# Twelve steps instead of three in a turn of an edge loop that three engines share

### Which function is being tuned?

```python
x_src = x[src]; x_dst = x[dst]
msg = logmap(x_src, x_dst, c)
msg = msg * edge_weight[:, None]
agg = jax.ops.segment_sum(msg, dst, num_segments=N)
...
def mobius_add(x, y, c):
    x2, y2 = (_sqnorm(x), _sqnorm(y))
    xy = jnp.sum(x * y, axis=-1, keepdims=True)
    num = (1.0 + 2.0 * c * xy + c * y2) * x + (1.0 - c * x2) * y
    den = 1.0 + 2.0 * c * xy + c * c * x2 * y2
    return num / jnp.maximum(den, MIN_NORM)
def logmap(p, base, c):
    sub = mobius_add(-base, p, c)
    sn = _norm(sub)
    sc = jnp.sqrt(c)
    return 2.0 / (sc * _lam(base, c)) * _artanh(sc * sn) * sub / sn
```

### What does the change do?

A turn of the loop in edge_steps holds 12 steps instead of three, on each of the three engines. The loop has 4 turns (steps 1 to 48) instead of 19 (steps 1 to 57), and steps 49 to 61 are written out, 13 of them instead of four. What each step does, its order, its buffers and its semaphores stay; the counts of signals in a turn are adapted. The loops of SyncE and GpSimd stay as they are.

```diff
-TURNS0 = (NH - 4) // 3
+LAP0 = 4
+TURNS0 = (NH - 4) // (3 * LAP0)
...
     with engine.Fori(0, TURNS0) as it:
         for c, per in counts:
             c.enter(it, per)
-        for u in range(1, 4):
-            body(it * 3 + u, u % 3, lambda k, u=u: it + (u + k) // 3, 4)
+        for u in range(1, 3 * LAP0 + 1):
+            body(it * (3 * LAP0) + u, u % 3, lambda k, u=u: it * LAP0 + (u + k) // 3, 4)
     for c, per in counts:
         c.leave(TURNS0, per)
-    for n in range(1 + 3 * TURNS0, NH):
+    for n in range(1 + 3 * LAP0 * TURNS0, NH):
         body(n, n % 3, lambda k, n=n: (n + k) // 3, NH - 1 - n)
...
-            edge_steps(act, edges0, (asked, 3))
+            edge_steps(act, edges0, (asked, 3 * LAP0))
...
-            edge_steps(dve, edges0, (own, 3 * STEPS0), (asked, 3))
+            edge_steps(dve, edges0, (own, 3 * LAP0 * STEPS0), (asked, 3 * LAP0))
```

### What did one profiled run look like?

How to read it: one execution, slowest core, us unless ns; L and a number is a source line. 1 busy time by engine, 2 the same in 40 slices (tenths; PEclk the granted TensorE clock), 3 DMA queues, 4 the chain that set the end, 5 groups by cost and what they waited for, 6 DMA issues and landing times.

```text
span 3085.8 us, 44812 instructions
## 1 busy us (share of the span) xinstructions
PE 1719.9 (56%) x9332; PEld 1237.9 (40%) x9333; DVE 2115.0 (69%) x8007; ACT 878.7 (28%) x2898; POOL 1679.8 (54%) x1576
## 2 busy tenths in 40 slices
PE   1110066676666666141288951677777777774382
PEld 0000044554554544130165530555555555553351
DVE  5888578878888867868722252877877877888342
ACT  0000053433443433111122100344345344442110
POOL 0000456555555545888877776666656656650234
PEclk8555588888888878565587865888888888886596
DMA  3000223333333267300000003333223223762153
GB/s 83 10 0 1 66 74 81 77 81 79 78 81 79 76 70 70 98 2 2 2 3 2 3 3 83 89 79 80 78 76 83 77 75 81 79 73 56 31 172 115
DMA packets 164179, 188.81 MB, mean 61 GB/s; under 512 B 89142, under 2 KB 130592, under 8 KB 163961
## 3 DMA queue, kind: packets, MB, share of 16 engines
q0 software_dynamic: 66816, 141.22, 22.8%
q1 hardware_dynamic: 83702, 31.43, 4.2%
q10 hardware_dynamic: 13444, 13.93, 1.4%
HBM read 156.49 MB, written 28.88 MB: 60 GB/s over the span
## 4 chain that ended last, share of the span: by engine, by line
DVE 39%; PE 25%; issue 21%; DVEq 5%; DMA 4%; POOL 3%; ACT 2%; SPq 2%; POOLq 0%; ACTq 0%
PE bank L694 6%; DVE work L1568 5%; PE bank L730 3%; PE bank L875 3%; DVE work L1547 2%; PE bank L838 2%; DVE acc_all L1578 2%; DVE work L1291 2%; SPq L373 1%; POOL work L574 1%; DVE bank L1423 1%; DVE work L1423 1%; DVE work L1502 1%; PE bank L965 1%; PE bank L908 1%
## 5 line engine op out<-in xcount | busy, mean ns | idle before, releaser
L574 POOL DMA_INDIRECT work<-table_gnn,work x496 | 501.5, 1011 | 723.3 <-DMA table_gnn<-rows 344.2
L559 POOL DMA_INDIRECT edges_by_src<-stage_pay,stage_pos x400 | 537.5, 1344 | 122.0 <-issue 115.6
L1568 DVE TENSOR_REDUCE work<-bank 125x4 f32<-125x512 f32 x496 | 305.4, 684 | 123.6 <-PE bank L778 123.6
L730 PE MATMUL bank<-work 128*125 128x257 f32 x992 | 304.6, 474 | 101.0 <-DVE work L1502 101.0
L1033 ACT ACTIVATE work<-bank 128x1 f32<-128x1 f32 (+5 forms) x675 | 162.3, 280 | 599.0 <-PE bank L758 199.6
L713 PE MATMUL bank<-acc_all,work 125*128 x992 | 224.5, 325 | 139.2 <-DVE work L1423 129.9
L730 PEld LDWEIGHTS bank<-work 128*125 128x125 f32 x992 | 231.9, 240 | 173.8 <-DVE work L1502 126.0
L598 POOL DMA_INDIRECT rows<-table_gnn,work x176 | 191.1, 1086 | 132.5 <-PE bank L694 65.6
L598 POOL DMA_INDIRECT tmp_all<-table_gnn,work x160 | 181.3, 1133 | 98.5 <-issue 50.0
L1423 DVE CUSTOM_DVE_ANT_0 bank<-work,bank 128x256 f32<-128x256 f32 x496 | 211.8, 427 | 28.0 <-ACT work L1033 17.4
L598 POOL DMA_INDIRECT work<-table_gnn,work x160 | 179.4, 1122 | 92.9 <-PE bank L694 48.6
(11 more groups left out here) (469 smaller groups left out, 4145.3 us busy)
## 6 DMA issues: line engine op xcount, KB each, us to landing
work<-table_gnn,work POOLq DMA_INDIRECT x656
x_by_expert<-work ACTq DMA_DIRECT2D x1, 7168.0 KB, 24.9
tmp_all<-x_by_expert SPq DMA_DIRECT2D x14, 512.0 KB, 5.0
y_by_expert<-work SPq DMA_DIRECT2D x14, 512.0 KB, 3.2
edges_by_src<-stage_pay,stage_pos POOLq DMA_INDIRECT x400, 2.6
table_gnn<-rows ACTq DMA_DIRECT2D x1, 3295.9 KB
table_gnn<-rows ACTq DMA_DIRECT2D x1, 3137.2 KB
x_rows<-in_x_dram SPq DMA_DIRECT2D x1, 3125.0 KB
```

Of the source, the lines that this page charges most:

```text
L559: pool.indirect_dma_start(out=buckets[which], out_offset=bass.IndirectOffsetOnAxis(ap=stage_pos[par][:, c:c + 1], axis=0), in_=stage_pay[p ...
L574: pool.indirect_dma_start(out=far0[slot][:, j, 0:S0], out_offset=None, in_=table0, in_offset=bass.IndirectOffsetOnAxis(ap=ebuf0[slot].bitc ...
L730: mm = pe.matmul(bank[6 + k][0:BN, 0:S0], hot_w[:, j, :], far0[slot][:, j, 0:S0], start=(jj == 0), stop=(jj == SUB - 1))
L1568: dve.tensor_reduce(tile_max[slot % 2][:, j, :], bank[(slot * T1 + j) % 3][0:BN, :].rearrange("p (h e) -> p h e", h=H), AX.X, ALU.max).the ...
```

### How fast was the old version?

| what | value |
|---|---|
| median of three executions | 3091.78 us |
| the profiled execution: its own time / its span | 3087.6 us / 3085.8 us |
| VectorE busy, of the span | 2115.0 us (69%) |
| TensorE matmul busy, of the span | 1719.9 us (56%) |
| GpSimd busy, of the span | 1679.8 us (54%) |
| ScalarE busy, of the span | 878.7 us (28%) |
| first to last product of L1502 (the first edge phase) | 405.0 to 1254.5 us |
| the chain that ended last: by engine | DVE 39%, PE 25%, issue 21% |

### What was predicted before the run?

The prediction took VectorE to set the pace in the first edge phase. Removing 15 of 19 jumps at about 1.85 us a turn gives 28 us, so 3092 - 28 = 3064 us, with a range of 3048 to 3081 us.

### Faster or slower?

New time over old: 0.995, so faster.

The change made the kernel faster by about half of the 28 us that were forecast; the median lies 2.4 us inside the slow end of the stated range (3048 to 3081 us). Fifteen executions of each on the same chips gave medians of 3078.58 us after the change (3067.74 to 3083.64) and 3093.29 us before it (3084.05 to 3100.62), 14.7 us less; the ratio is 0.995 with a 95% interval of 0.9939 to 0.9962. The profiled execution after the change has a span of 3076.5 us, against 3085.8 us before.

What follows compares the result with a forecast made beforehand.

Steps and rivals of the forecast that it cites:

- the idle time of VectorE at the end of each loop turn: First edge phase: VectorE idles at each jump back, 18 pauses of 2.33 us, 42.0 us together; the change removes 15 jumps.
- The fear that the longer stream of instructions might be fetched with new pauses: First edge phase: about 1 us of fetch pause in each of 61 later steps, about 3125 us; slower by over 0.3%: 0.06.
- the conversion of 15 pauses into time: First edge phase: about 1.85 us a turn comes back from the removed jumps, 28 us in all.
- the lower sum: First edge phase: least gain, 15 x 1.46 = 22 us, since pauses let TensorE and ScalarE get ahead.
- the phases behind: After the first edge phase: they start about 28 us earlier and should keep their lengths, as GpSimd's scatter follows the last gather.
- The ceiling of 35 us: First edge phase: the most the change could gain, 15 removed jumps x 2.33 us = 35 us.
- a milder rival of the forecast: First edge phase: a few fetch pauses and a hidden wait for TensorE or an edge load, near 3080 us; no separate chance.
- TensorE's sums waited for VectorE in 61 of 62 steps: First edge phase: sums waited for VectorE's weighted matrix, gathers for those sums, read as VectorE setting the pace.
- The spacing of the gathers: First edge phase: the step across a turn's end lasts 14.62 us, the one before 13.16 us, a difference of 1.46 us.

### Why the forecast had the sign right and the size double

**What was right.** The forecast took the idle time of VectorE at the end of each loop turn for the price of the jump, and it was that. In steps 4 to 50 the pauses went from 15 (31.2 us) to 3 (7.0 us) when twelve steps went into a turn instead of three. Only a turn that jumps back has one: the last turn, behind which the program goes straight on, ends without a pause. The fear that the longer stream of instructions might be fetched with new pauses did not come true: after the change VectorE waited at the start of a step for "issue" only three times from step 4 to step 50, each time at a turn's end. The Trainium skill, page "Runtime: NRT & Kernel Launch", section "Instruction fetch mechanics", says that a taken branch to a target outside the two pages of instructions that are held forces a fetch of the target's page before execution goes on. The trace agrees as far as it goes, with 2.1 us at each jump and nothing where no jump is; that the time is a fetch, and that the target lay outside, no run here shows. The page "Advanced Engine Details and Errata", section "Control Flow Timing", gives about 108 ns for a compare-and-branch; here the pause was twenty times that, and the measurement decides: by the page's figure the branch itself would be the small part of it.

**What was wrong.** The forecast was that 3092 us less 28 us would leave 3064 us, within 3048 to 3081 us. The step that failed was the conversion of 15 pauses into time: 1.85 us of each was to come back, 28 us, with 22 us as the lower sum. Measured, 12 pauses of together 24.2 us went in steps 4 to 50, and that stretch became shorter by 1.4 us (mean of two traces of each kernel), or 0.1 us a pause. The whole kernel gained 14.7 us in the medians, and 10.3 us as the mean of two traced pairs. Most of it came from later steps and phases. The forecast priced the two jumps there like the others, and expected the phases behind to keep their lengths. That the median of 3078.58 us fell into the range is in good part luck. The ceiling of 35 us was a little high too: its 2.33 us a pause is a mean over 18 pauses with two of 4.2 and 4.4 us in late steps, where edge records are waited for as well; in steps 4 to 50 a pause was 2.1 us. Nearest to what happened came a milder rival of the forecast, that a wait which the jump had hidden would come out and leave the time near 3080 us. It named TensorE or an edge load; it was the gathered rows.

**The main cause.** VectorE was not alone in setting the pace. With three buffers for the gathered rows, TensorE's sums of a step release the gathers whose rows VectorE needs two steps later, and after the change this ring takes 27.3 us for two steps in about half of the stretch: 0.7 us to the first sum, 6.3 us of sums, 0.8 us to the first gather, 10.0 us of gathers, 1.9 us of landing and 7.5 us on VectorE. That is 13.6 us a step. Before the change VectorE's own path, 12.68 us for a bare step and about 2.1 us for a jump in every third, came to 13.4 us a step; 6.5 us of waits at dot products in the 46 steps add 0.1 us, and the pace was 13.6 us (the last 0.1 us is not accounted for). The two limits were almost equal, so taking the jumps away only exposed the other one. A part of the ring's length came with the change: TensorE's sums took 5.4 to 5.7 us before where they were slow, and 6.1 to 6.4 us after it in 16 of the 46 steps (10 in a second trace), at a granted clock of 0.50. With sums of 5.4 us the ring took 26.6 us. The ring shows as longer waits at the dot products, for gathered rows (3.4 to 21.9 us) and for ScalarE (3.1 to 17.8 us). The main evidence is a kernel that keeps all the work and all twelve steps in a turn and has a fourth buffer: its steps 4 to 50 took 598.2 us instead of 626.4 us, and the whole 3049.51 us. With six gathers in place of eight, which shortens the ring by 2.5 us and leaves out part of the messages, the form with twelve steps in a turn took 3037.73 us and the form with three 3080.41 us, while with eight gathers the forms are 14.7 us apart. With four of ScalarE's eight distance tiles left out instead, the pace stayed at 13.6 us a step and the time was 3074.84 us; a chain through ScalarE was not the limit.

**Why the rows did not warn.** The forecast saw gathers waiting for sums and read GpSimd as a follower with time to spare: it sat idle for 2.9 to 4.9 us in the three steps that it looked at. That TensorE's sums waited for VectorE in 61 of 62 steps did not decide it either: after the change they waited for it in all 46 steps of the stretch, at a pace that VectorE did not set alone. Idle time on an engine says that its throughput is enough; it says nothing about the latency of a ring that the engine is part of. The warning was in the trace before: VectorE's first dot product began most often 2.8 to 3.5 us after the last gather of its step, where the rows need 1.9 us to land. That left about 1 us in two steps, while the removal of a jump asks for 2 us in three. The spacing of the gathers (14.62 us across a turn's end against 13.16 us for the step ahead of it), taken as a lower bound of what comes back, was none: it compares two steps of one pace and does not say what the next limit is.

**Where the gain did come from.** Steps 50 to 61 became 5.4 us shorter (169.5 to 164.1 us, means of two). The timeline of VectorE before the change, at a turn's end in this stretch:

```profile
1102.13 1.27 DVE L1502 TENSOR_TENSOR work<-work 128x500 f32<-128x500 bf16 x2
1107.80 0.17 DVE L1397 TENSOR_TENSOR work<-item_base,work 128x8 f32<-128x8 f32 x1 [4.40 <-issue]
...
1119.31 1.27 DVE L1502 TENSOR_TENSOR work<-work 128x500 f32<-128x500 bf16 x2
```

and the same step after it, in written-out code:

```profile
1102.98 1.27 DVE L1503 TENSOR_TENSOR work<-work 128x500 f32<-128x500 bf16 x2
1107.57 0.17 DVE L1398 TENSOR_TENSOR work<-item_base,work 128x8 f32<-128x8 f32 x1 [3.33 <-DMA work<-edges_by_dst]
...
1118.62 1.27 DVE L1503 TENSOR_TENSOR work<-work 128x500 f32<-128x500 bf16 x2
```

Here a step begins with a wait for edge records in either form, and the jump made it longer: 17.18 us against 15.64 us for the step. That the jump delays the request of the next records is a reading and was not tried. Behind these steps GpSimd's scatter of the edges for the second layer follows its last gather; it started 6.3 us earlier after the change and ended 8.7 us earlier (means of two pairs), which is most of the 10.3 us. Counted from VectorE's last products, another 3.6 us came after the edge phase (1832.7 to 1829.1 us, means of two, but 5.8 us in one pair and 1.4 us in the other); its cause stays open, as do the 4 us or so by which the medians differ by more than the traces.

### What carries over to other kernels?

Before a pause on the busiest engine is priced, add up every ring of buffers that passes through it: from the release of a buffer, over the refill and its landing, to the next release, divided by the number of steps that it spans (two here). If the ring's time a step is within a microsecond or two of the pace, the pause is worth only that difference, however idle the other engines look. Then remove both limits together: twelve steps in a turn gave 14.7 us, and with a fourth buffer beside it the kernel was 46.5 us below the kernel before. What the fourth buffer alone would give was not run.

### What did the runs show of the hardware that was not expected?

- TensorE's clock was part of the ring: the 16 matmuls of a step's sums took 3.74 us at a granted clock of 1.00 (2.4 GHz) and 6.3 us at 0.50 (1.2 GHz), in neighbouring steps. The low clock came after a wait of 2.12 us for VectorE. The kernel with the fourth buffer had a granted clock of 0.86 from 458 to 1084 us, the kernel after the change 0.82.
- From 1085 us on, the DMA engines were busy twice as much of the time while they moved less, in both kernels. The windows view after the change (from, to and length; busy us of TensorE, its weight loads, VectorE, ScalarE and GpSimd; granted clock, DMA share, GB/s):

```profile
1085.00:1250.00 165.00, 98.36 (x474) 69.57 (x473) 119.41 (x784) 51.42 (x177) 89.99 (x91) 0.77 0.65 64
460.00:1080.00 620.00, 423.86 (x2192) 310.81 (x2190) 496.71 (x3325) 253.77 (x867) 353.63 (x364) 0.82 0.31 79
```

The DMA share goes from 0.31 to 0.65 and the rate from 79 to 64 GB/s; the steps there last about 15 us. GpSimd's indirect transfers make the difference: before the change they filled 28.9% of the DMA engines' time for 12.37 MB from 900 to 1060 us, and 67.2% for 10.52 MB from 1080 to 1240 us (the last 10 us of it are the scatter). Why they are slower was not tried.
- A jump back cost VectorE 1.9 to 2.5 us, with three steps in a turn as with twelve, and the end of the last turn cost nothing that the trace shows.
